# A routed down projection as fp16 products of scaled parts, with part of the splitting on GpSimd

## The edit

The down weights are scaled by a common factor and split into fp16 high and low parts that lie side by side. ScalarE takes the squares for the factor, scales and makes high parts; VectorE makes low parts. The hidden columns are split in the same way, ScalarE making the high and VectorE the low part. Each of the six down products becomes one of 384 columns (high hidden by both weight parts) and one of 192 (low hidden by high weights), and the evacuation adds the two sums in two operations. The output's PSUM place moves to the tile's own second bank. The gate and up parts are spread anew (`parts_beside`), and GpSimd makes the low part of the first 128 rows of experts 4 to 7. `PEEL`, the number of unrolled pairs of tiles, also sets where the load of the second shared expert stands in SyncE's queue.

```diff
+LOW_UP = 2048.0
...
-        FIRST_SPLIT = 3
-        split_at = {at_: divmod(p, 2) for p, at_ in enumerate([(1, 5), (2, 2), (2, 4), (3, 0), (3, 3), (3, 5)])}
-        assert len(split_at) == 2 * FIRST_SPLIT
-
-        def split_beside(tile):
-
-            e = tile - 1 + FIRST_SPLIT
-            return [(e, 0), (e, 1)] if tile > 0 and e < NE else []
-
-        PEEL = (NE - FIRST_SPLIT + 2) // 2
+        split_at = {(2, 2): 0, (2, 3): 1, (2, 4): 2, (2, 5): 3, (3, 0): 4, (3, 1): 5, (3, 2): 6}
+        down_split_at = {(3, 3): (0, 1), (3, 4): (2, 3), (3, 5): (4, 5)}
+        down_scaled_at = {(2, 3): 0, (2, 4): 1, (2, 5): 2, (3, 0): 3, (3, 1): 4, (3, 2): 5}
+        squares_at = {(1, 1): (0, 1), (1, 2): (2, 3), (1, 3): (4, 5), (1, 4): (6,), (1, 5): (7,)}
+        parts_beside = {1: (7, 8), 2: (9,), 3: (10, 11), 4: (12, 13), 5: (14, 15)}
+        first_beside = {tile: [p // 2 for p in parts if p % 2 == 0] for tile, parts in parts_beside.items()}
+        first_by_pool = min(e for parts in first_beside.values() for e in parts)
+        down_scaled_beside = {2: 6, 6: 7}
+        down_beside = {6: 6, 7: 7}
+        PEEL = NE // 2
+
+        def down_raw(e):
+
+            return dn_raw[:, e] if e < NE - 1 else dn_last[:]
...
-            for e in range(NE):
-                sp.dma_start(ex_dn_sb[:, e], ex_dn[e]).then_inc(s_exd, 16)
+            for e in range(NE - 1):
+                sp.dma_start(dn_raw[:, e], ex_dn[e]).then_inc(s_exd, 16)
...
+            pool.dma_start(dn_last[:], ex_dn[NE - 1]).then_inc(s_exdlast, 16)
...
+            raw_flat = ex_raw[:].rearrange("p e k n -> p (e k n)")
+
+            def first_rows_low(e):
+                pool.wait_ge(s_exhigh, 2 * e + 1)
+                pool.wait_ge(s_exlow, 2 * e)
+                at_, raw = e * SPLIT, raw_flat[:, 2 * e * ROW:(2 * e + 1) * ROW]
+                nc.gpsimd.tensor_scalar(raw, raw, w_up[:], 1.0, ALU.mult, ALU.mult).then_inc(s_exscaled, 1)
+                pool.wait_ge(s_exscaled, e - first_by_pool + 1)
+                nc.gpsimd.tensor_tensor(ex16[:, at_ + ROW:at_ + 2 * ROW], raw, ex16[:, at_:at_ + ROW], ALU.subtract).then_inc(s_exlow, 1)
+
             pool.wait_ge(s_tok, 1)
             for j in range(SLOT_TILES):
                 if j >= 2:
                     pool.wait_ge(s_xt, j - 1)
                 gather_rows(j)
+                for e in first_beside.get(j - 2, ()):
+                    first_rows_low(e)
...
+            def down_squares(e):
+
+                if e == 0:
+                    act.wait_ge(s_exd, 16 * (NE - 1))
+                elif e == NE - 1:
+                    act.wait_ge(s_exdlast, 16)
+                if e > 0:
+                    act.wait_ge(s_dnsq, e)
+                nc.scalar.activation(dn16[:, 0].rearrange("p c a d -> p (c a d)")[:, 0:FC * D], down_raw(e).rearrange("p c d -> p (c d)"), ACT.Square,
+                                     accum_out=dn_norms[:, e:e + 1]).then_inc(s_dnsq, 1)
+
+            def down_high(e):
+
+                act.wait_ge(s_dnscaled, e + 1)
+                if e > 0:
+                    act.wait_ge(s_dnlow, e)
+                nc.scalar.activation(dn16[:, e, :, 0], down_raw(e), ACT.Copy, scale=1.0 / LOW_UP).then_inc(s_dnhigh, 1)
+
+            def down_scaled(e):
+
+                if e == 0:
+                    act.wait_ge(s_dnup, 2)
+                nc.scalar.activation(down_raw(e), down_raw(e), ACT.Copy, scale=dn_up[:]).then_inc(s_dnscaled, 1)
...
                     if (b, c) in split_at:
                         high_part(split_at[b, c])
+                    for e in down_split_at.get((b, c), ())[0:1]:
+                        down_high(e)
                     silu_chunk(unit(0, b, c), c, sh_h)
+                    for e in down_split_at.get((b, c), ())[1:2]:
+                        down_high(e)
+                    if (b, c) in down_scaled_at:
+                        down_scaled(down_scaled_at[b, c])
+                    for e in squares_at.get((b, c), ()):
+                        down_squares(e)
...
-                nc.scalar.copy(hid_t[n][:], ps[:, 6:8, :].rearrange("p a n -> p (a n)")[:, 0:FF].rearrange("p (c n) -> p c n", c=FC)).then_inc(s_hte, 1)
+                nc.scalar.activation(hid_t[n][:, 0].rearrange("p c n -> p (c n)"), ps[:, 6:8, :].rearrange("p a n -> p (a n)")[:, 0:FF], ACT.Copy,
+                                     scale=1.0 / LOW_UP).then_inc(s_hth, 1)
+
+            def beside_tile(tile):
+                for p in parts_beside.get(tile, ()):
+                    high_part(p)
+                if tile in down_beside:
+                    down_high(down_beside[tile])
+                if tile in down_scaled_beside:
+                    down_scaled(down_scaled_beside[tile])
 
...
-                e, part = p
+                e, part = divmod(p, 2)
                 dve.wait_ge(s_exhigh, 2 * e + part + 1)
-                if e > 0 and part == 0:
-                    dve.wait_ge(s_exlow, (3 * e + 1) // 2)
+                if e > 0:
+                    dve.wait_ge(s_exlow, p)
                 rows = slice(part * TAIL, P)
                 high = ex16[rows, bass.ds(e * SPLIT + part * (2 * ROW), ROW)]
                 nc.vector.scalar_tensor_tensor(out=ex16[rows, bass.ds(e * SPLIT + ROW + part * ROW, ROW)],
                                                in0=raw_flat[rows, bass.ds((2 * e + part) * ROW, ROW)], scalar=w_up[rows], in1=high,
                                                op0=ALU.mult, op1=ALU.subtract).then_inc(s_exlow, 1)
+
+            def down_scales():
+
+                dve.wait_ge(s_dnsum, 1)
+                scales(ps[:, 7, 0:NE], dn_root, dn_up, dn_down, 1.0, s_dnup)
+                dve.wait_ge(s_dnup, 1)
+                nc.vector.tensor_scalar(dn_up[:], dn_up[:], LOW_UP, None, ALU.mult).then_inc(s_dnup, 1)
+                link(nc.vector.tensor_scalar(hid_up[:], w_up[:], 2.0 ** -31, None, ALU.mult))
+                link(nc.vector.tensor_scalar(out_down[:], gu_down[:], 2.0 ** 27, None, ALU.mult))
+                link(nc.vector.tensor_scalar(out_down[:], out_down[:], out_down[:], dn_down[:], ALU.mult, ALU.mult))
+                link(nc.vector.tensor_scalar(weight[:], weight[:], out_down[:], None, ALU.mult))
+
+            def down_low(e):
+
+                dve.wait_ge(s_dnhigh, e + 1)
+                if e > 0:
+                    dve.wait_ge(s_dnlow, e)
+                nc.vector.scalar_tensor_tensor(out=dn16[:, e, :, 1], in0=dn16[:, e, :, 0], scalar=-LOW_UP, in1=down_raw(e),
+                                               op0=ALU.mult, op1=ALU.add).then_inc(s_dnlow, 1)
...
             def routed_hidden(j, n):
                 dve.wait_ge(s_rs, j + 1)
                 up = ps[:, 3 * n:3 * n + 3, :].rearrange("p a n -> p (a n)")[:, FF:2 * FF]
-                nc.vector.scalar_tensor_tensor(out=hid[:, n], in0=up, scalar=gu_down[:], in1=hid[:, n],
+                nc.vector.scalar_tensor_tensor(out=hid[:, n], in0=up, scalar=hid_up[:], in1=hid[:, n],
                                                op0=ALU.mult, op1=ALU.mult).then_inc(s_rh, 1)
 
             def routed_out(j, n):
                 dve.wait_ge(s_ry, j + 1)
-                nc.vector.tensor_copy(sy[:, n], ps[:, 7, 256:256 + D]).then_inc(s_rye, 1)
+                nc.vector.tensor_scalar(sy[:, n], ps[:, 3 * n + 1, D:2 * D], 1.0 / LOW_UP, None, ALU.mult).then_inc(s_rsum, 1)
+                dve.wait_ge(s_rsum, j + 1)
+                nc.vector.tensor_tensor(sy[:, n], ps[:, 3 * n + 1, 0:D], sy[:, n], ALU.add).then_inc(s_rye, 1)
+
+            def hidden_low(j, n):
+                dve.wait_ge(s_hth, j + 1)
+                nc.vector.scalar_tensor_tensor(out=hid_t[n][:, 1].rearrange("p c n -> p (c n)"), in0=hid_t[n][:, 0].rearrange("p c n -> p (c n)"),
+                                               scalar=-LOW_UP, in1=ps[:, 6:8, :].rearrange("p a n -> p (a n)")[:, 0:FF],
+                                               op0=ALU.mult, op1=ALU.add).then_inc(s_hte, 1)
+
+            def beside_tile(tile):
+                for p in parts_beside.get(tile, ()):
+                    if p % 2:
+                        low_part(p)
+                if tile in down_beside:
+                    down_low(down_beside[tile])
 
...
             def down(j, n, e):
                 pe.wait_ge(s_hte, j + 1)
                 for c in range(FC):
-                    ins = mm(ps[:, 7, 256:256 + D], hid_t[n][:, c], dn_flat[:, bass.ds(e * (FC * D) + c * D, D)], start=c == 0, stop=c == FC - 1)
+                    mm(ps[:, 3 * n + 1, 0:2 * D], hid_t[n][:, 0, c], dn_flat[:, bass.ds(e * (FC * 2 * D) + c * 2 * D, 2 * D)], start=c == 0, stop=False,
+                       skip_group_check=True)
+                    ins = mm(ps[:, 3 * n + 1, D:2 * D], hid_t[n][:, 1, c], dn_flat[:, bass.ds(e * (FC * 2 * D) + c * 2 * D, D)], start=False, stop=c == FC - 1,
+                             skip_group_check=True)
                 ins.then_inc(s_ry, 1)
 
-            def routed(j, n, e, e_before, loads):
```

(80 more changed lines are left out.)

## What the kernel has to compute

```python
x = layernorm(h).reshape(T, 192)                       # T = 4 * 513
scores = softmax(x @ gate_w.T)                         # 8 experts
topk_w, topk_idx = top_2(scores); topk_w /= topk_w.sum(-1) + 1e-8
def swiglu(e):                                         # inner size 768
    return (silu(x @ gate[e].T) * (x @ up[e].T)) @ down[e].T
out = h + mean(swiglu(shared e), 2 shared experts) \
        + sum(topk_w[e] * swiglu(routed e), the token's 2 experts)
```

## The kernel as it stood

| what | value |
|---|---|
| median of the runs | 828.09 us |
| profiled execution, and its span | 832.63 us, 830.7 us |
| TensorE, VectorE, ScalarE, GpSimd busy | 774.3, 532.7, 410.8, 116.0 us |
| 560 to 600 us: TensorE, VectorE, ScalarE, GpSimd busy | 39.30, 14.56, 11.10, 14.85 of 40 us |
| ScalarE high part, 1536 columns | 1564 ns |
| VectorE low part, 1536 columns | 1809 ns |
| load of the second shared expert, first issue | 539.48 us |

### One profiled run, no edit

One profiled execution on the slowest core, in us unless ns is written; L12 is line 12 of the kernel. 1 busy time (PEld: TensorE's weight loads), 2 busy tenths in 40 slices (PEclk: granted clock), 3 DMA queues, 4 the chain that ended last, 5 costly groups with the idle time before them and its releaser, 6 DMA issues.

```text
span 830.7 us, 14493 instructions
## 1 busy us (share of the span) xinstructions
PE 774.3 (93%) x5373; PEld 603.0 (73%) x5374; DVE 532.7 (64%) x994; ACT 410.8 (49%) x542; POOL 116.0 (14%) x140
## 2 busy tenths in 40 slices
PE   1999999999999789989999999999999999998998
PEld 1998999999999536767666667667667667665666
DVE  4689999999999788887297459533333333313333
ACT  2888988797888555532523337322222222221111
POOL 0000000000000001133301111145111111027500
PEclk9999999999999979999999999999999999998999
DMA  9382011212010120412994001141111111113200
GB/s 364 101 249 64 32 63 32 65 33 64 32 63 32 50 56 1 181 72 70 288 237 97 13 24 34 50 134 33 44 33 33 44 33 33 32 34 96 71 19 20
DMA packets 25751, 62.85 MB, mean 76 GB/s; under 512 B 4556, under 2 KB 13024, under 8 KB 25584
## 3 DMA queue, kind: packets, MB, share of 16 engines
q1 hardware_dynamic: 21056, 46.43, 19.0%
q0 software_dynamic: 4224, 10.58, 4.6%
q10 hardware_dynamic: 432, 5.31, 1.6%
HBM read 54.69 MB, written 7.61 MB: 75 GB/s over the span
## 4 chain that ended last, share of the span: by engine, by line
PE 56%; DVE 24%; ACT 11%; issue 6%; DMA 2%; POOL 1%; SPq 0%; DVEq 0%; POOLq 0%; ACTq 0%
PE ps L1801 16%; PE ps L1814 9%; PE ps L1658 9%; PE ps L1679 6%; DVE split L948 5%; ACT split L670 4%; PE ps L1494 4%; ACT feat L661 4%; PE ps L1808 3%; DVE feat L941 3%; PE ps L1614 3%; ACT feat L660 2%; DVE turns L940 2%; DVE feat L944 2%; PE ps L1558 2%
## 5 line engine op out<-in xcount | busy, mean ns | idle before, releaser
L1801 PE MATMUL ps<-ex,sx_t 128*128 x600 | 142.5, 379 | 4.1 <-issue 2.9
L1511 PE MATMUL ps<-w,split 128*128 (+1 forms) x1536 | 130.3, 246 | 9.6 <-DVE split L948 9.6
L1511 PEld LDWEIGHTS ps<-w,split 128*128 128x128 f16 x1536 | 126.1, 98 | 14.5 <-issue 11.0
L1494 PE MATMUL ps<-w_tok_sb,feat 128*128 (+1 forms) x704 | 119.7, 331 | 17.8 <-ACT feat L661 17.5
L1494 PEld LDWEIGHTS ps<-w_tok_sb,feat 128*128 128x128 f32 x704 | 116.1, 193 | 17.6 <-issue 17.6
L1658 PE MATMUL ps<-x,sh 128*128 128x512 f16 (+2 forms) x600 | 119.6, 344 | 0.7 <-POOL x L585 0.7
L1801 PEld LDWEIGHTS ps<-ex,sx_t 128*128 128x128 f16 x600 | 58.6, 98 | 61.8 <-issue 9.0
L1408 DVE TENSOR_SCALAR sx_t<-ps 128x256 f16<-128x256 f32 x40 | 17.0, 425 | 133.6 <-PE ps L1794 133.3
L837 ACT ACTIVATE sh_h<-ps,gu_down 128x512 f32<-128x512 f32 x48 | 33.0, 687 | 123.6 <-PE ps L1658 123.6
L1658 PEld LDWEIGHTS ps<-x,sh 128*128 128x128 f16 x600 | 50.2, 99 | 51.5 <-issue 6.0
L884 ACT COPY hid_t<-ps 128x768 f32<-128x768 f32 x40 | 32.0, 799 | 111.2 <-PE ps L1808 110.8
(11 more groups left out here) (226 smaller groups left out, 941.5 us busy)
## 6 DMA issues: line engine op xcount, KB each, us to landing
stage<-gu SPq DMA_DIRECT2D x36, 320.0 KB, 3.1
ex_raw<-gu SPq DMA_DIRECT2D x8, 768.0 KB, 22.0
ex_raw<-gu SPq DMA_DIRECT2D x16, 384.0 KB, 24.0
ex_dn_sb<-ex_dn SPq DMA_DIRECT2D x8, 576.0 KB, 8.1
x_sb<-x_t SPq DMA_DIRECT2D x8, 512.0 KB, 10.8
w_tok_sb<-w_tok ACTq DMA_DIRECT2D x1, 4032.0 KB, 17.3
slots_y<-sy SPq DMA_DIRECT2D x40, 96.0 KB, 1.6
rows_x<-xn POOLq DMA_DIRECT2D x4, 512.0 KB, 3.6
```

The costliest lines, as they stand in the source:

```text
L1494: ins = mm(ps[:, j, 0:D], feat[slot_][:, which, j * P:(j + 1) * P], flat[:, bass.ds((3 * t + i) * 2 * D + which * D, D)], start=first and ...
L1511: ins = mm(ps[:, j, D:2 * D], split[i - 1][:, low, which, j * P:(j + 1) * P], weights(w_low, which), start=False, stop=last and which == 1 ...
L1801: ins = mm(ps[:, 3 * n + q, :], sx_t[n][:, x, k], ex16[:, bass.ds(e * SPLIT + at_, PIECE)], start=m == 0, stop=m == 4)
```

## Expected

TensorE was taken to bound the routed stretch. 828 - 6 (tiles) + 11 (GpSimd waits) + 8 (load) + 4 (shared blocks, tail) - 2 (overlapping stalls) gave about 843 us; predicted 842 us, range 828 to 853.

## On the chip

The edit cost 4.4% of the run time.

The changed kernel took 862.26 us (median of four runs, 860.74 to 866.09) against 826.57 us before: 1.0437 times the time before, 95% interval 1.0391 to 1.0484. The profiled execution has a span of 864.3 us, 33.6 us more than before.

What follows compares the result with a forecast made beforehand.

Steps and rivals of the forecast that it cites:

- undisturbed routed tiles: Routed tiles without new waits: 0.5 us less TensorE work per tile, 20 us in all, of which 6 us is collected.
- 6.07 us for a tile: TensorE's time for one routed tile before the change, 1.95 us of it the down projection.
- The later evacuation: Ahead of TensorE's hidden transposes: two dependent operations, some 0.75 us, so the transposes come only about 0.2 us sooner.
- The waits on GpSimd: VectorE's next low part waits for GpSimd, beside tiles 2 to 5: stalls of about 1, 5, 1 and 4 us.
- The step for the work itself: GpSimd's low part work: 0.69 and 1.16 us for 512 columns, so about 5.5 us for an expert's 1536.
- The late load: Second shared expert loaded behind two more stores, 12 us later, with about 4 us to spare: some 8 us of stall.
- The fuller shared blocks: In the shared blocks, which become fuller: about 3 us added.
- The longer tail: At the end of the kernel: a longer tail, 1 us added.

## Review

### Why the prediction was wrong

The prediction was 842 us, with a range of 828 to 853; the kernel took 862.26 us, against 826.57 us before. The direction was right, and the size was not.

- **Main cause, and the step that failed.** The step was that the undisturbed routed tiles gain 6 us in all, the shorter down projection less a later evacuation. They lost time: the 14 loop pairs went from 12.50 to 13.3 us, about 11 us in place of the gain. The cause is the order of TensorE's queue. Behind the down projection's products stand the loop's branch and three register reads of expert numbers, ahead of the next pair's first product. From the release of the down projection (the moment its input, the transposed hidden rows, is ready) to that product it took 3.7 us in the kernel before, in the changed one and in two variants with other release times; the trace of the changed kernel divides it into some 0.8 us for the down projection's addresses, 0.5 for the branch, 2.2 for the reads and 0.2 for the rest. VectorE's new low hidden part releases 1.0 us later, and the fp16 products end 0.5 us sooner, so the pause at each pair's head grew by 1.5 us, 21 us over 14 pairs. With the release moved forward alone (TensorE waits for ScalarE's high hidden part, and the smaller products read that) the pause fell to 0.7 us and the kernel took 845.48 us; with the release moved back in the kernel before, fp32 products untouched, its pause grew to 1.2 us and it took 850.69 us; with two of the three reads moved off the head of the changed kernel the pause fell to 0.14 us, a pair took 11.76 us, and the kernel 845.28 us.
- The prediction looked for waits between engines and had no term for the "issue" of 0.2 us at each head. Its 6.07 us for a tile was read ahead of the loop; a pair in the loop took 12.50 us and not 12.14. That issue was the end of a sequence that the engine's own work covered up to that 0.2 us: no slack was left for a later release or for shorter work. The Trainium skill ("Perfetto Trace Analysis", section "Per-instruction lifecycle: what the profiler-reported window actually captures") states that an instruction of the sequencer alone waits for its semaphores there, and that the sequencer fetches the next one only afterwards. By that rule the release starts the sequence. The trace agrees: the first address operation of the down projection starts at 676.4 us, with the release at 676.41, and the 3.7 us stay the same.
- **The later evacuation** was sized too high. A tile's hidden transposes wait until the output of the tile before is out of PSUM, which now takes two operations. This was put at 0.3 us a tile, the 0.5 us gained less the 0.2 us left. It showed as 0.3 us in a pair, at the second tile alone; with the pause gone a pair gained 0.74 us on the kernel before, and not 0.4.
- **The waits on GpSimd** came out near the forecast, but in part by luck. VectorE's next low part of the weights waits for GpSimd's, and the low hidden part that TensorE needs stands behind it. 11 us of stalls were forecast beside tiles 2 to 5. TensorE waited 8.6 us there, twice 4.31 us, each behind 1.55 and 3.1 us of GpSimd and 1.82 us of VectorE. Behind each wait the down projection also took 2.89 and 2.98 us instead of 1.47, at a granted clock of 0.56 and 0.50, for which the forecast had no term. The step for the work itself, 5.5 us for an expert, was too long: 4.65 us. With the parts back on VectorE the kernel took 858.51 us, so GpSimd's use costs some 4 us on balance.
- **The late load** was right. The second shared expert was loaded behind two more stores, and GpSimd's split of it held up the gather of a tile's rows: 8 us forecast, a wait of 7.1 us for the gather measured, and 854.78 us with the load put back alone, 7.5 us less.
- **The fuller shared blocks**, 3 us forecast for the added splitting work ahead of the routed tiles, stay open. Tile 1 began 2.6 us later, at 491.52 us, but in variants with the same code ahead of it it began between 487.01 and 496.82 us, so the difference can't be told from one trace. **The longer tail**, 1 us forecast, did not show in the whole: the last tile's wait grew from 1.0 to 1.98 us, but from tile 37 to the end it took 117.6 us instead of 118.0.

### What to carry to other kernels

A pause put down to "issue" at the head of a loop may be the visible end of a longer sequence: measure from the release of the last wait ahead of it, and if that time stays the same from case to case, every later release and every shorter product behind it turns into pause, one to one. Register reads belong where the queue has work of its own to cover them, not right behind a wait. When a constant sets more than one place, as PEEL set both the unrolling and the place of a load, read off each place what moves with it.

### What was not expected of the hardware

- Two reads of an expert number into TensorE's registers held its queue for 1.55 us (with them moved, release to head fell from 3.70 to 2.15 us), more than the 1.47 us of a tile's twelve fp16 products. The read itself, a TENSOR_LOAD, took 0.30 us in the trace, but with the register work behind it the reads started 0.75 us apart. The Trainium skill ("DMA: Bandwidth & Descriptors", section "Latency and other measured facts") puts the floor of a `tensor_load` at some 600 ns, by which two would take an estimated 1.2 us at least. Here the load alone is below that floor and the whole read above it.
- The heads of the pairs unrolled ahead of the loop, which have the three reads and no branch, pause as well: 1.04 us at tile 3 of the changed kernel. In the loop the counter and branch took 0.5 us of the 3.7.
- After the wait of 4.31 us beside tile 3 TensorE's granted clock was 0.56 in the mean over the next down projection (518.65 to 521.54), between its levels of 1.2 and 2.4 GHz, and that took 2.89 us instead of 1.47. With GpSimd's low parts given back to VectorE the waits there were 1.51 us at most, the clock behind the one ending at 513.17 us was 1.00, its upper level, and the down projection took 1.64 us. What the clock alone cost was not isolated.
- GpSimd took 1.55 us for a product with a scale over 1536 columns and 3.10 us for a subtraction of two tiles, where VectorE did both in one operation of 1.82 us. The Trainium skill ("GPSIMD Engine Reference", section "Engine selection") has GpSimd about twice as slow as VectorE with two inputs and roughly at line rate with one. For two inputs the trace agrees roughly: 3.10 us against 1.82, 1.7 times. For one input no VectorE operation of this size stands beside it.
